# A transformer layer: lam's matmul inside q's matmuls, and P's transposes inside v's

## The diff under test

- `lamq` and `sel` have 128 rows instead of 64; the rows from 64 on are zeros, so lam's matmul has 128 rows, with the same result.
- `lam_rows(g)` is issued between the fourth and the fifth of q's eight matmuls, instead of before the first (for `g` over 0).
- In odd half steps without an output projection, from `i = 7` to `i = 21` and in `i = 55`, the eight transposes of P are issued between the fourth and the fifth of v's matmuls, instead of after the eighth.
- On ScalarE, `lam_out` follows the first exponential of its half step instead of preceding it.

```diff
-    lamq = at("lamq", [64, 2048], BF16, offset=a_w2 + 20480)
-    sel = at("sel", [64, 1024], BF16, offset=a_w2 + 24576)
+    lamq = at("lamq", [128, 2048], BF16, offset=a_w2 + 20480)
+    sel = at("sel", [128, 1024], BF16, offset=a_w2 + 24576)
...
-        e.dma_start(sel[:, :], sel_d.ap()).then_inc(sem["c_sel"], 16)
-        e.wait_ge(sem["lam0"], 1)
+        e.dma_start(sel[0:64, :], sel_d.ap()).then_inc(sem["c_sel"], 16)
+        e.wait_ge(sem["lam0"], 2)
...
             for cc in range(8):
                 if p == 0 and cc % 2 == 0:
                     xt_ready(s, cc // 2)
+                if cc == 4 and g:
+                    lam_rows(g)
                 i = mm(b6_ps[:, :], wqkvT[:, p * 1024 + cc * 128:p * 1024 + cc * 128 + 128], xT_at(s, cc, 0, 512), cc == 0, cc == 7)
...
-        def v_unit(m):
+        def v_unit(m, between=None):
...
+                    if between is not None and cc == 4:
+                        p_transpose(between)
                     i = mm(b6_ps[:, :], xT_at(s, cc, tt * 128, 128), wv, cc == 0, cc == 7)
...
             if g == 0:
+                e.wait_ge(sem["lam0"], 1)
                 e.wait_ge(sem["c_sel"], 16)
...
+            split = odd and 0 <= u - 2 and 4 <= g + 1 < NP and i not in WO_BY_HS
             if 0 <= u < NU:
                 score_unit(u)
-            if not odd and 0 < g < NP:
-                lam_rows(g)
             if not odd and g < NP:
                 q_unit(g)
             if odd:
                 if g == 0:
                     v_unit(0)
                 if g + 1 < NP:
-                    v_unit(g + 1)
-            if 0 <= u - 2 < NU:
+                    v_unit(g + 1, u - 2 if split else None)
+            if 0 <= u - 2 < NU and not split:
                 p_transpose(u - 2)
...
-            if not odd and 0 < g < NP:
-                lam_out(e, g)
             if 0 <= u < NU:
...
                 exp_part(e, u, 0)
+            if not odd and 0 < g < NP:
+                lam_out(e, g)
+            if 0 <= u < NU:
                 exp_part(e, u, 1)
...
+        e.memset(sel[64:128, :], 0.0).then_inc(sem["lam0"], 1)
         e.memset(lamq[:, :], 0.0).then_inc(sem["lam0"], 1)
```

## What the kernel has to compute

```python
# x: (8, 2048, 1024); 16 heads of 64; 8 chunks of 256 positions
qkv = x @ Wqkv.T
q, k, v = jnp.split(qkv, 3, axis=-1)            # heads of 64
log_pos = jnp.log(jnp.arange(T, dtype=jnp.float32) + 1.0)[:, None]
h1 = jax.nn.relu(log_pos @ Wl1.T + bl1)
lam = jax.nn.sigmoid(h1 @ Wl2.T + bl2).T        # (16 heads, T)
scores = jnp.einsum('bhnqd,bhnkd->bhnqk', qc, kc) * scale
scores = scores * lam[None, :, :, None, :]      # by head and key position
attn = jax.nn.softmax(scores, axis=-1)          # within a chunk
out = jnp.einsum('bhnqk,bhnkd->bhnqd', attn, vc)
x = _layernorm(x + out @ Wout.T + bout)
probs = jax.nn.softmax(x @ Wr.T, axis=-1)       # 8 experts, only the last is used
h = jax.nn.gelu(x @ W1[7] + b1[7], approximate=False)
y = (h @ W2[7] + b2[7]) * probs[:, 7:8]
x = _layernorm(x + y)
```

## Where the time went without the edit

| | |
|---|---|
| median of 3 runs | 820.9 us (820.81 to 821.02) |
| profiled execution, its own time | 821.45 us |
| spans of the eight cores in it | 817.7 to 819.2 us |
| mean granted clock of TensorE | 0.995 (0.997 on core 1) |
| busy, TensorE matmuls | 773.4 us (94%) |
| busy, ScalarE | 336.6 us (41%) |
| busy, VectorE | 327.8 us (40%) |
| busy, GpSimd | 214.4 us (26%) |

### Profiler output for the unedited kernel

How to read it: one execution, slowest core, us unless ns; L and a number is a source line. 1 busy time by engine, 2 the same in 40 slices (tenths; PEclk the granted TensorE clock), 3 DMA queues, 4 the chain that set the end, 5 groups by cost and what they waited for, 6 DMA issues and landing times.

```text
span 818.9 us, 13416 instructions; the slowest of 8 cores (817.7 to 819.2 us)
## 1 busy us (share of the span) xinstructions
PE 773.4 (94%) x4332; PEld 360.8 (44%) x4332; DVE 327.8 (40%) x626; ACT 336.6 (41%) x848; POOL 214.4 (26%) x397
## 2 busy tenths in 40 slices
PE   4888889999999999689999999999999999999996
PEld 0444444444444444344444444444444444444443
DVE  2445455666666656625505440025410135200333
ACT  5276666666666666542221124420033300233210
POOL 8034477666666556561000000000000000000000
PEclk9999999999999999899999999999999999999999
DMA  9996588558756647969791220002210012200021
GB/s 136 178 158 125 108 118 130 98 107 133 129 109 108 107 56 144 257 190 182 217 281 37 67 92 12 1 1 80 74 52 1 1 52 78 78 1 1 26 78 51
DMA packets 29042, 78.94 MB, mean 96 GB/s; under 512 B 3632, under 2 KB 3952, under 8 KB 27824
## 3 DMA queue, kind: packets, MB, share of 16 engines
q0 software_dynamic: 14976, 29.37, 26.3%
q1 hardware_dynamic: 13856, 48.68, 19.0%
q10 hardware_dynamic: 144, 0.05, 0.0%
HBM read 90.47 MB, written 30.41 MB: 148 GB/s over the span
## 4 chain that ended last, share of the span: by engine, by line
PE 90%; ACT 3%; DVE 3%; issue 2%; DMA 1%; DVEq 0%; POOL 0%; SPq 0%; ACTq 0%; POOLq 0%
PE b_ps L401 41%; PE sc_ps L401 29%; PE av_ps L401 9%; PE tr_ps L401 7%; PE tr_ps L521 3%; ACT pex L772 1%; DVE nm L830 1%; PE tr_ps L418 1%; DMA lamq<-llo 1%; ACT vtok L800 0%; DVE pts L838 0%; ACT vtok L796 0%; ACT h L674 0%; ACT h L677 0%; DVE rr L851 0%
## 5 line engine op out<-in xcount | busy, mean ns | idle before, releaser
L401 PE MATMUL sc_ps<-x1T,w1r 128*128 128x512 bf16 x768 | 168.7, 379 | 0.0
L767 ACT ACTIVATE hT<-sc_ps,cst_sb 128x512 bf16<-128x512 f32 x128 | 87.8, 688 | 175.7 <-PE sc_ps L401 175.7
L358 POOL TENSOR_SCALAR pex<-pex,rr 128x256 bf16<-128x256 bf16 x256 | 117.4, 472 | 148.5 <-DVE rr L851 148.3
L772 ACT ACTIVATE pex<-sc_ps,nm 128x256 bf16<-128x256 f32 x256 | 119.8, 479 | 81.6 <-DVE nm L830 78.3
L401 PE MATMUL b_ps<-xT,wqkvT 128*128 128x512 bf16 x512 | 124.7, 387 | 7.7 <-DMA xT<-xt 4.3
L401 PEld LDWEIGHTS sc_ps<-x1T,w1r 128*128 128x128 bf16 x768 | 74.8, 98 | 89.4 <-issue 0.4
L401 PE MATMUL b_ps<-w2sb,hT 128*128 128x512 bf16 x512 | 111.8, 379 | 0.0
L963 DVE SCALAR_TENSOR_TENSOR xres<-bbc,p,xres 128x1024 f32<-128x1024 f32 x16 | 20.5, 1280 | 155.1 <-ACT xres L812 155.1
L830 DVE TENSOR_REDUCE nm<-sc_ps 128x4 f32<-128x1024 f32 x64 | 77.3, 1208 | 1.6 <-PE sc_ps L401 1.3
L401 PEld LDWEIGHTS b_ps<-w2sb,hT 128*128 128x128 bf16 x512 | 50.2, 98 | 60.4
L401 PEld LDWEIGHTS b_ps<-xT,wqkvT 128*128 128x128 bf16 x512 | 46.4, 98 | 67.0 <-issue 22.6
(11 more groups left out here) (97 smaller groups left out, 630.5 us busy)
## 6 DMA issues: line engine op xcount, KB each, us to landing
w1img<-w POOLq DMA_DIRECT2D x32, 256.0 KB, 5.1
xres<-z1d SPq DMA_DIRECT2D x16, 512.0 KB, 3.6
out<-xres SPq DMA_DIRECT2D x32, 256.0 KB, 2.3
w1r<-w1img SPq DMA_DIRECT2D x3, 2048.0 KB, 24.0
xring<-x SPq DMA_DIRECT2D x10, 512.0 KB, 6.1
z1d<-xring SPq DMA_DIRECT2D x10, 512.0 KB, 4.7
w2img<-w POOLq DMA_DIRECT2D x20, 256.0 KB, 5.1
w2sb<-w2img SPq DMA_DIRECT2D x5, 1024.0 KB, 13.6
```

The source lines that it names most:

```text
L358: k = e.tensor_scalar(q, q, rr[:, (u % 2) * 4 + j:(u % 2) * 4 + j + 1], 1.0, ALU.mult, ALU.mult)
L401: return e.matmul(out, lhsT, rhs, start=start, stop=stop, skip_group_check=True)
L767: e.activation(hT[:, f * 512:f * 512 + 512], sc_ps[:, (n % 4) * 512:(n % 4) * 512 + 512], AF.Gelu, bias=cst[:, f:f + 1], scale=1.0).then_i ...
L772: return e.activation(pex[:, (u % 4) * 1024 + j * 256:(u % 4) * 1024 + j * 256 + 256], sc_ps[:, (u % 2) * 1024 + j * 256:(u % 2) * 1024 + ...
```

## Timing with the edit

The kernel now needs 3.1% more time.

The kernel after took 846.13 us (median; 846.06 to 846.78), the kernel before 820.96 us beside it: ratio 1.0307, interval 1.0293 to 1.0321. It is 25.2 us slower, which is the forecast direction, but 1.1 us above the upper end of the forecast range.

What follows compares the result with a forecast made beforehand. TensorE was taken as the limit, ScalarE and VectorE close behind; k's delays of 12.5 and 4.1 us plus some 1 for merged statistics, about 17.5 us, all on the path, gave 838 us, range 828 to 845.

Steps and rivals of the forecast that it cites:

- The main cause: lam's copy moves behind the first exponential on ScalarE; k's matmuls write the bank it frees, so k starts later.
- The path doesn't contain lam's matmul: Behind a projection, the first exponential waits for VectorE's maximum after the z1 sum and statistics, not for TensorE's q.
- 0.66 us per pair behind a projection: Nineteen pairs behind an output projection: k starts 0.66 us later each, lam's gain included, 12.5 us in all.
- 1 us in all for the statistics: Pairs behind a projection where statistics are also merged: k somewhat later still, some 1 us in the sum.
- 0.45 us per pair without projection: Nine pairs without projection: k starts at 86.62 instead of 86.17, 0.45 us later each, 4.1 us in all.
- The gain of the transposes: Nine odd half steps without projection: half of v, some 0.85 us, covers most of the output matmul's 1.22 us wait.
- 0.3 us per pair for lam's matmul inside q: Nineteen pairs behind a projection: lam's matmul no longer waits for VectorE's z1 sum, an estimated gain of 0.3 us each.
- The strongest way to the other side: Maximum earlier by as much as TensorE, k's bank free, only 13 us of gains left: 808 us; chance of faster 0.07.

## Looking back

### Why the prediction got the cause and missed the size

**The main cause, forecast and shown.** lam's copy on ScalarE was moved behind the first exponential of its half step. k's matmuls write the PSUM bank which that copy frees, so k came to wait for the exponential, and the exponential waits for VectorE's maximum. With this move alone, made in the kernel before, the kernel took 845.94 us (821.18 before); with everything of the change but this move it took 812.41 us. The Trainium skill says in "PSUM — Partial Sum Buffer", section "Engine vs sequencer instructions", that ScalarE's queue is strict FIFO. The traces agree: in the kernel after, the copy's input was ready at 224.86, and the copy started at 226.32, right behind the exponential.

**The path doesn't contain lam's matmul: right.** The prediction said that the first exponential hangs on the projection, over the z1 sum, the statistics and the maximum. From the z1 sum (VectorE's addition of the projection to x) to the exponential it is 2.88 us before, after, and with the copy alone moved. So it made no difference whether lam's matmul stood ahead of q or inside it: with the copy late it was 845.94 and 846.13 us.

**0.66 us per pair behind a projection: too small, and this is the largest part of the miss.** The forecast of 838 us was the sum of a delay of k in 19 such pairs, in nine without projection, and about 1 us more. For the 19 the prediction took one pair, let k start 0.04 us after the copy's end, and added 1 us in all for the statistics that are merged in half of the pairs. In fact k starts 1.19 us after the exponential (0.12 to 0.14 from the copy's end to TensorE's first instruction). In a plain pair it had started 0.44 after it, which makes 0.75 us. In a pair with merged statistics the kernel before was already nearer to the edge, as its timeline shows:

```profile
219.80 0.21 DVE L908 BATCH_NORM_AGGREGATE mv<-bns 128x2 f32<-128x12 f32 x1
...
220.62 0.59 ACT L780 COPY lams<-b_ps 128x512 f32<-128x512 f32 x1
...
221.33 0.47 ACT L772 ACTIVATE pex<-sc_ps,nm 128x256 bf16<-128x256 f32 x1
...
221.46 1.89 PE L401 MATMUL b_ps<-xT,wqkvT 128*128 128x512 bf16 x8
```

k started 0.13 us after the exponential there, and 1.19 in the kernel after (215.39 and 216.58): 1.06 us. The pace agrees: with the copy alone moved, plain pairs mostly went from 10.17 to 10.91 us and those with merged statistics from 9.72 to 10.77. The mean over the nineteen intervals from pair 12 to pair 31, one of them without projection, rose by 0.88 us (9.89 to 10.77), 16.8 us in all where the sum had 13.5.

**0.45 us per pair without projection: too small again.** With the copy alone moved, eight pairs took 9.67 us each instead of 9.11, 0.57 more, 4.5 us in all; the sum had 4.1 for nine. The handoff is the missing part: k's first weights are loaded 0.22 us after the copy's end (81.82 and 82.04), where 0.04 was assumed.

**The early pairs: left out of the sum.** The copy stands behind the exponential from the very first one on, and that one is preceded by ScalarE's load of the exponential's table, 1.28 us. With the copy alone moved, k waited 1.69 us there, that pair took 8.57 us instead of 6.72 and the next one 11.43 instead of 10.36, 2.9 us for the two. The Trainium skill gives ~1283 ns for such a load in "ScalarE: Activation LUTs", section "What ACT_TABLE_LOAD costs", and the trace agrees. It adds a drain of ~1380 ns, which doesn't show here: the exponential starts at 43.25, and the load ahead of it, from 41.96, ends at 43.24. With this term and the two corrections the sum is 2.9 + 4.5 + 16.8 = 24.2 us, where the prediction had 17.5 and 25.2 was measured. On each of the eight cores the copy alone moved cost 24.2 to 24.5 us from pair 1 to pair 31; the rest of the 25.2, up to 1 us, is no larger than the spread of the cores' first pairs, and it stays open.

**The gain of the transposes is real but absorbed: right.** The prediction said that the shorter wait of the output matmul doesn't move the exponential, so that it is lost at k. With the transposes put back behind v in the changed kernel it took 846.91 us, a ratio of 1.0312 (1.0297 to 1.0327) beside 1.0307 (1.0293 to 1.0321). In the kernel before, moving the transposes into v alone gave 814.9 us, 0.9921 (0.9904 to 0.9937). Its size was set at 0.85 us per pair, half of v; the pairs went from 9.00 to 8.27, 0.73 us, and the kernel gained 6.3 us. A wait of 0.48 us was left, since VectorE's maximum stands ahead of the copy of the transposed P (it ends at 86.09 in the kernel after, while the transposes are through at 85.70).

**0.3 us per pair for lam's matmul inside q: right in one half of the pairs, too large in the other.** The kernel with everything of the change but the moved copy is compared with the one that has only the transposes moved. Its plain pairs behind a projection took 9.88 us instead of 10.17, 0.29 less. Those with merged statistics took 9.61 instead of 9.72, 0.11 less: there ScalarE's small operations on the statistics stand ahead of lam's copy, as this timeline of the kernel with the copy ahead shows, and k started 0.63 us after the transposes instead of 0.45.

```profile
195.69 0.20 ACT L745 ACTIVATE rstd<-lnt 128x1 f32<-128x1 f32 x1
...
195.83 0.58 ACT L784 COPY lams<-b_ps 128x512 f32<-128x512 f32 x1
195.93 0.61 PE L525 MATMUL tr_ps<-identbf,pex 128*128 128x128 bf16 x8
196.53 0.56 PEld L401 LDWEIGHTS b_ps<-xT,wqkvT 128*128 128x128 bf16 x4 [0.16 <-issue]
```

In the early pairs lam's move is a loss: q of pair 4 starts at 58.40 instead of 56.34. In the half step of the first exponential lam's result comes later, and its copy holds up the load of the exponential's table, which starts 2.99 us after the scores instead of 1.81. That puts off ScalarE's copy of v, for which q of the next pair waits. So the two moves on TensorE were worth 8.8 us together (6.3 for the transposes, 2.5 for lam), not 13. The gain of lam's move is only the wait for the z1 sum. The matmul itself takes as much of TensorE's time in both places: from the start of the scores to the start of q it was 0.53 us with lam between them (83.45 to 83.98 in the kernel before, where nothing was waited for), and now it is 0.33 for the scores (212.16 to 212.49) and 0.21 for lam (79.27 to 79.48).

**The strongest way to the other side**, 808 us, needed the maximum to come earlier by as much as TensorE did, so that k would find its bank free. It didn't: k waited for lam's copy 31 times in the changed kernel, 32.8 us in all. With the copy left ahead of the exponential the gains came out at 812.41 us.

### What to carry to other kernels

An instruction on an in-order engine brings the wait of whatever stands ahead of it to everyone who waits for it. Before a copy that frees a bank is moved behind another instruction, ask when that other one can start and how much room the next writer of the bank has: here k had started 0.13 to 0.65 us after the exponential, and could start only some 1.2 after it once the copy stood between them. When one pair of a pipeline is costed, read a pair of each kind, with the tightest and the first ones among them, because fixed costs such as a table load sit in the first. The Trainium skill advises in "Perfetto Trace Analysis", section "Matmuls", to let independent groups rotate through different PSUM banks so that the evacuation of one overlaps the next; the traces here show what a shared bank costs when it is evacuated late, and another bank for lam wasn't tried.

### What the runs showed of the hardware

From the end of ScalarE's copy to the first weight load of the matmuls that wait for it, 0.10 to 0.22 us passed (226.89 to 227.01, 216.44 to 216.54, 81.82 to 82.04). lam's matmul took 373 ns with 64 rows and 379 with 128. The matmul behind it started 0.30 us after it when the rows changed from 64 to 128 between the two (83.68 and 83.98), and 0.21 after it inside q (79.27 and 79.48). The Trainium skill says in "TensorEngine Tiling (Array Packing)", section "Key Properties", that changing the tiling mode drains TensorE; a difference of 0.09 us agrees with that. It was no gain here, because the same step then stands between the scores and q.
